# Attention: float32 probabilities against values of four heads in column groups

### What does this kernel compute?

```python
# x: (8, 256, 128), context: (8, 256, 128), H = 16 heads, d = 8
scores = q @ k.T / sqrt(8) (+ bias, mask)      # (256, 256)
p = softmax(scores)                            # over keys
o = p @ v                                      # (256, 8) a head, 128 wide over the heads
x = x + tanh(gate) * (o, or o @ Wo + bo)       # Wo in the second and third layer
```

### Which lines change?

The values are kept as float32, 8 columns, a column of ones and zeros up to 32 columns per head (`vA`), and are now the stationary operand; the float32 probabilities move past them. Four heads (two units `v`) write the four groups of 32 output partitions of one bank, so the result has the head dimension on partitions; ScalarE and VectorE each copy one bank of it to `oT`, and TensorE transposes it back in eight float32 transposes per batch item, for which `SLOTS` has a new entry. VectorE then divides straight from the accumulator. The float16 exponential, the subtraction, the row sums and the three-part split of the values on GpSimd are gone. In the second attention the key-side bias is no longer added by three bf16 matmuls for one head of the pair; VectorE adds it for both heads instead of one, and GpSimd no longer splits it. Some buffers of the last FFN's gates move. The core of the diff:

```diff
-VW = 3 * (DH + 1)
+VW = 32
...
-        vE = sb("vE", [P, NT, H, 3, DH + 1], bf16)
+        vA = sb("vA", [P, NT, H, VW])
         nm = sb("nm", [P, NT, H])
         nmp = sb("nmp", [P, NT, 2, H], bf16)
         nmT = sb("nmT", [P, T], bf16)
-        osum = sb("osum", [P, NT, H, DH + 1])
...
-                    def values(v):
-                        b, j = divmod(v, NK)
-                        if j == 0 and b:
-                            pe.wait_ge(*upto("o_read", a, b))
-                        pe.wait_ge(*upto("p_low", a, v + 1))
-                        if v == 0:
-                            pe.wait_ge(*upto("v_ready", a, 1))
-                        for hh_ in range(HP):
-                            h = HP * j + hh_
-                            for qt in range(2):
-                                for kt in range(2):
-                                    at = hh_ * 2 * S + kt * S + qt * P
-                                    for n, part in enumerate((pH, pL)):
-                                        last = pe.matmul(bank(6 + qt)[:, h * VW:(h + 1) * VW],
-                                                         part[:, v % NPB, at:at + P],
-                                                         vE[:, 2 * b + kt, h].rearrange("p n d -> p (n d)"),
-                                                         start=kt + n == 0, stop=kt + n == 2)
+                    def values(w):
+
+                        b, jj = divmod(w, NK // 2)
+                        pe.wait_ge(*upto("p_ready", a, 2 * w + 2))
+                        if w == 0:
+                            pe.wait_ge(*upto("vf", a, 1))
+                        if b and jj % 2 == 0:
+                            pe.wait_ge(*upto(("oT_act", "oT_dve")[jj // 2], a, b))
+                        for kt in range(2):
+                            for g in range(2 * HP):
+                                at = g % HP * 2 * S + kt * S
+                                last = pe.matmul(ps[32 * g:32 * g + VW, 6 + jj // 2, jj % 2 * S:(jj % 2 + 1) * S],
+                                                 vA[:, 2 * b + kt, 2 * HP * jj + g, :],
+                                                 pT[:, (2 * w + g // HP) % NPB, at:at + S],
+                                                 start=kt == 0, stop=kt == 1)
                         last.then_inc(sem("pv"), 1)
+
+                    def heads_back(s, b):
+
+                        for name in ("oT_act", "oT_dve"):
+                            pe.wait_ge(*upto(name, a, b + 1))
+                        for qt in range(2):
+                            for jj in range(NK // 2):
+                                at = b * S + qt * P
+                                last = pe.transpose(bank(s + qt)[:, jj * P:(jj + 1) * P], oT[:, jj, at:at + P],
+                                                    W["ident"][:])
+                        last.then_inc(sem("back"), 1)
 
...
-                        bias = {0: [], 1: [b1k[:, n, 2 * b:2 * b + 2, :] for n in range(3)],
-                                2: [l2_bias_k[:]]}[a]
+                        bias = [l2_bias_k[:]] if a == 2 else []
                         for hh_ in range(HP):
                             shift = nmT[:, b * S:(b + 1) * S].unsqueeze(1).to_broadcast([P, 2, S])
                             pe.matmul(bank(s + hh_).rearrange("p (t k) -> p t k", t=2),
                                       W["sel_m"][:, HP * j + hh_:HP * j + hh_ + 1].to_broadcast([P, P]), shift,
                                       start=True, stop=False, skip_group_check=True)
 
-                            for part in bias if a != 1 or hh_ == 0 else []:
+                            for part in bias:
                                 pe.matmul(bank(s + hh_), ident_b[:], part.rearrange("p t k -> p (t k)"), start=False,
                                           stop=False, skip_group_check=True)
...
                             scores_for_exp(s, n)
-                            if n >= NPB - 1:
-                                values(n - NPB + 1)
-                    for v in range(2 * NK - NPB + 1, 2 * NK):
-                        values(v)
+                            if n >= 3 and n % 2:
+                                values(n // 2 - 1)
+                    values(NK - 1)
+                    heads_back(2 * (len(SLOTS) % 3), 1)
...
-                            act.wait_ge(*upto("p_low", a, v - NPB + 1))
+                            act.wait_ge(*upto("pv", a, v // 2 - 1))
                         scores = ps[:, s:s + 2, :].rearrange("p n k -> p (n k)")
-                        if HIGH_BY_ACT(a, v):
-                            if v >= NPB:
-                                act.wait_ge(*upto("pv", a, v - NPB + 1))
-                            act.activation(pH[:, v % NPB, :], scores, ACT.Exp)
                         act.activation(pT[:, v % NPB, :], scores, ACT.Exp).then_inc(sem("p_ready"), 1)
+                        if v == 6 or v == 2 * NK - 1:
+                            b = v // NK
+                            act.wait_ge(*upto("pv", a, NK // 2 * b + 2))
+                            act.activation(oT[:, 0:2, b * S:(b + 1) * S], bank(6).rearrange("p (n k) -> p n k", n=2),
+                                           ACT.Copy).then_inc(sem("oT_act"), 1)
...
-                    def row_sum(b):
-
-                        dve.wait_ge(*upto("pv", a, NK * (b + 1)))
-                        for qt in range(2):
-                            ins = dve.tensor_reduce(osum[:, 2 * b + qt], ps[:, 6 + qt, 0:H * VW].rearrange(
-                                "p (h n d) -> p h d n", h=H, n=3), AX.X, ALU.add)
-                        ins.then_inc(sem("o_read"), 1)
-
                     def bias(s, v):
 
                         b = v // NK
                         dve.wait_ge(*upto("s2", 1, v + 1))
-                        dve.tensor_tensor(bank(s + 1).rearrange("p (t k) -> p t k", t=2),
-                                          bank(s + 1).rearrange("p (t k) -> p t k", t=2),
-                                          bfull[:, 2 * b:2 * b + 2, :], ALU.add).then_inc(sem("biased"), 1)
-
-                    def low(v):
-
-                        dve.wait_ge(*upto("p_ready", a, v + 1))
-                        if v >= NPB:
-                            dve.wait_ge(*upto("pv", a, v - NPB + 1))
-                        if not HIGH_BY_ACT(a, v):
-                            step(dve.tensor_copy(pH[:, v % NPB, :], pT[:, v % NPB, :]))
-                        dve.tensor_tensor(pL[:, v % NPB, :], pT[:, v % NPB, :], pH[:, v % NPB, :], ALU.subtract)\
-                           .then_inc(sem("p_low"), 1)
-                        if v == NK + NPB - 3:
-                            row_sum(0)
+                        both = ps[:, s:s + 2, :].rearrange("p g (t k) -> p g t k", t=2)
+                        full = bfull[:, 2 * b:2 * b + 2, :].unsqueeze(1).to_broadcast([P, HP, 2, S])
+                        dve.tensor_tensor(both, both, full, ALU.add).then_inc(sem("biased"), 1)
+
+                    def oT_low(b):
+
+                        dve.wait_ge(*upto("pv", a, NK // 2 * (b + 1)))
+                        dve.tensor_copy(oT[:, 2:4, b * S:(b + 1) * S], bank(7).rearrange("p (n k) -> p n k", n=2))\
+                           .then_inc(sem("oT_dve"), 1)
+
+                    def normalise(s, b):
+
+                        dve.wait_ge(*upto("back", a, b + 1))
+                        heads = ps[:, s:s + 2, :].rearrange("p t (h d) -> p t h d", h=H)
+                        own = rc[:, 2 * b:2 * b + 2, :]
+                        step(dve.reciprocal(own, heads[:, :, :, DH]))
+                        dve.tensor_tensor(att[:, 2 * b:2 * b + 2, :].rearrange("p t (h d) -> p t h d", h=H),
+                                          heads[:, :, :, 0:DH],
+                                          own.unsqueeze(3).to_broadcast([P, 2, H, DH]), ALU.mult)\
+                           .then_inc(sem("att_part"), 1)
 
...
+                        if kind == "back":
+                            normalise(2 * (k % 3), n)
+                        if kind == "exp" and n == NK + 3:
+                            oT_low(0)
+                    oT_low(1)
+                    normalise(2 * (len(SLOTS) % 3), 1)
...
-SLOTS += [("exp", NK - 2), ("shift", 1)] + [("exp", _n) for _n in range(NK - 1, 2 * NK)]
-DVE_LAG = 2
-
-
-def HIGH_BY_ACT(a, v):
-
-    return v < NK or (v % 8 != 3 if a == 1 else v % 3 != 2)
-
+SLOTS += [("exp", NK - 2), ("shift", 1)] + [("exp", _n) for _n in range(NK - 1, NK + 5)]
+SLOTS += [("back", 0)] + [("exp", _n) for _n in range(NK + 5, 2 * NK)]
 
 
```

More of the change, by code:

```diff
@@ L95, in flamingo @@
         bfull = sb("bfull", [P, NT, S])
[L96 to L99, removed]
+        b1 = sb("b1", [P, (E0 + 1) * P])
+        b1q = b1[:, 0:NT * S].bitcast(bf16).rearrange("p (n t k) -> p n t k", n=2, t=NT)
+        wo_sum = b1[:].rearrange("p (e d) -> p e d", d=P)
         qS = sb("qS", [P, NK, T], bf16)
@@ L157, in flamingo @@
```

(76 more changed lines are left out.)

7 lines of the change are left out of this document (2 added, 5 removed).

### Where does the old version spend its time?

How to read it: one execution, slowest core, us unless ns; L and a number is a source line. 1 busy time by engine, 2 the same in 40 slices (tenths; PEclk the granted TensorE clock), 3 DMA queues, 4 the chain that set the end, 5 groups by cost and what they waited for, 6 DMA issues and landing times.

```text
span 2124.0 us, 26949 instructions
## 1 busy us (share of the span) xinstructions
PE 1619.3 (76%) x10628; PEld 809.8 (38%) x10628; DVE 1257.0 (59%) x2499; ACT 933.9 (44%) x1271; POOL 305.2 (14%) x245
## 2 busy tenths in 40 slices
PE   4778947786777993976777897489596789667958
PEld 3346323452235632344123643235312464324522
DVE  2786666544287576753448757574426766766442
ACT  0555444424364552622536535352253653445233
POOL 2060010001306002000122400200021420110003
PEclk9989968886597995987577998699557799778956
DMA  8000000001100000000200000000020000000001
GB/s 289 11 11 1 1 1 1 6 0 72 34 1 10 1 1 1 1 6 5 85 17 1 11 1 1 0 6 1 6 84 17 11 1 1 1 1 6 1 23 71
DMA packets 28972, 42.40 MB, mean 20 GB/s; under 512 B 3696, under 2 KB 18048, under 8 KB 28080
## 3 DMA queue, kind: packets, MB, share of 16 engines
q1 hardware_dynamic: 28832, 40.52, 5.6%
HBM read 38.41 MB, written 2.10 MB: 19 GB/s over the span
## 4 chain that ended last, share of the span: by engine, by line
PE 60%; DVE 24%; ACT 7%; issue 4%; DMA 2%; POOL 2%; SPq 1%; POOLq 0%; DVEq 0%; ACTq 0%
PE ps L514 5%; PE ps L683 5%; DVE nm L989 4%; PE ps L524 4%; PE ps L696 4%; PE ps L369 3%; PE ps L403 3%; PE ps L450 3%; PE ps L608 3%; PE ps L455 3%; DVE rl L1022 3%; PE ps L610 3%; PE ps L597 3%; PE ps L387 3%; DVE hT L1134 2%
## 5 line engine op out<-in xcount | busy, mean ns | idle before, releaser
L989 DVE TENSOR_REDUCE nm<-ps 128x4 f32<-128x1024 f32 x192 | 230.0, 1220 | 71.8 <-PE ps L408 71.5
L238 POOL TENSOR_TENSOR rstd<-vare,mhalf 128x4 f32<-128x4 f32 x40 | 40.4, 1011 | 1495.0 <-DVE vare L938 1457.2
L1022 DVE TENSOR_TENSOR rl<-hT,ex 128x1024 f16<-128x1024 f32 x192 | 232.2, 1219 | 26.1 <-ACT hT L784 25.0
L783 ACT ACTIVATE ex<-ps 128x1024 f16<-128x1024 f32 x164 | 168.1, 1025 | 103.8 <-DVE ps L1011 60.5
L784 ACT ACTIVATE hT<-ps 128x1024 f32<-128x1024 f32 x192 | 194.1, 1026 | 0.2
L1134 DVE SCALAR_TENSOR_TENSOR hT<-ex,rl 128x512 f32<-128x512 f32 x144 | 134.7, 956 | 73.4 <-ACT rl L804 73.3
L514 PE MATMUL ps<-w_l_wo,hT 128*128 128x128 f32 x1152 | 141.6, 284 | 33.1 <-DVE hT L1134 33.1
L514 PEld LDWEIGHTS ps<-w_l_wo,hT 128*128 128x128 f32 x1152 | 140.7, 201 | 49.9 <-DVE hT L1134 39.0
L450 PE MATMUL ps<-nmT,w_sel_m 128*128 128x512 bf16 x384 | 143.4, 402 | 11.2 <-DVE nm L989 6.9
L803 ACT ACTIVATE ex<-ps,l_exp_bias 128x512 f32<-128x512 f32 x144 | 100.9, 701 | 114.0 <-PE ps L524 73.9
L683 PE MATMUL ps<-ex,w_l_w 16*128 16x512 f32 x512 | 123.0, 1047 | 33.3 <-ACT hT L878 28.5
(11 more groups left out here) (285 smaller groups left out, 2830.0 us busy)
## 6 DMA issues: line engine op xcount, KB each, us to landing
b1k<-f_gate_rows SPq DMA_DIRECT2D x24, 256.0 KB
b1q<-f_gate_rows SPq DMA_DIRECT2D x16, 256.0 KB
bfull<-f_gate_rows SPq DMA_DIRECT2D x16, 256.0 KB
w_l_w<-in_l_w SPq DMA_DIRECT2D x3, 1024.0 KB
w_l_wo<-in_l_wo SPq DMA_DIRECT2D x1, 2304.0 KB
w_l_wi<-in_l_wi SPq DMA_DIRECT2D x1, 2304.0 KB
m<-in_mask_q SPq DMA_DIRECT2D x4, 512.0 KB, 3.5
m<-in_mask_k SPq DMA_DIRECT2D x4, 512.0 KB, 3.5
```

Of the source, the lines that this page charges most:

```text
L783: act.activation(pH[:, v % NPB, :], scores, ACT.Exp)
L989: dve.tensor_reduce(nm[:, 2 * b:2 * b + 2, HP * j:HP * j + HP].rearrange("p t g -> p g t"), ps[:, s:s + 2, :].rearrange("p g (t k) -> p g ...
L1022: dve.tensor_tensor(pL[:, v % NPB, :], pT[:, v % NPB, :], pH[:, v % NPB, :], ALU.subtract)\
```

### How long did it take before?

| what | value |
|---|---|
| time, median of 3 | 2125.42 us (2123.57 to 2126.74) |
| the profiled execution's own time | 2125.81 us |
| its span in the profile | 2124.0 us |
| mean granted TensorE clock | 0.799 |
| TensorE busy | 1619.3 us (76%), 10628 matmuls |
| VectorE busy | 1257.0 us (59%) |
| ScalarE busy | 933.9 us (44%) |
| GpSimd busy | 305.2 us (14%) |
| first attention, busy in 87 to 103 us | TensorE 13.74, VectorE 14.64, ScalarE 12.98 |
| second attention, busy in 249 to 265 us | TensorE 15.69, VectorE 14.85, ScalarE 11.76 |
| third attention, busy in 356 to 374 us | TensorE 17.56, VectorE 15.63, ScalarE 14.50 |

### Did it help?

Change in run time: -5.8%.

The kernel takes 2005.6 us (median of four executions, 1994.56 to 2007.85) against 2126.08 us before: a ratio of 0.9423, 95% interval 0.9387 to 0.9459.

A forecast was written before the change was run, and what follows sets the result against it. The gain was taken to depend on each attention's bound: VectorE and ScalarE in the first, TensorE in the second's interleaved part and the third. Savings of 16 us a turn, 62 in all, plus perhaps a few, gave 2060 us, range 2015 to 2100.

The forecast's parts named there:

- less GpSimd work beside the first FFN may add a few: First FFN: reduced GpSimd work beside it may save a few us more, named after the 62 us sum.
- the tail is "even": End of the third attention: row sums and subtraction are traded for evictions and transposes, with no net gain.
- Second attention, forecast 12 us a turn: Second attention: 3 us saved in the interleaved part, 9 us from pair 5 on, without the 5.2 us hole.
- TensorE full: Second attention, interleaved part: TensorE bounds the 3.3 us period; dropping three bias matmuls brings 2.7, 3 us saved.
- First attention, forecast 4 us a turn: First attention, no bias: VectorE and ScalarE bind before, TensorE later at about 1.4 to 1.7 us a pair; 4 us saved.
- Third attention, forecast nothing: Third attention: it keeps its bias matmuls and TensorE already fills it, so nothing is saved.
- TensorE already fills it: Third attention: TensorE is already full there with the bias matmuls kept, hence no gain.
- The values on TensorE: Value matmuls in attention: 0.94 us for two pairs, half the last FFN out-projection's 1.87; TensorE gains nothing on values.
- The way to the other side: Attentions: 256-column matmuls still cost 0.234 us, 90 us lost, about 2150 us; lower clock pushes likewise; slower: 0.11.
- The eight transposes: TensorE in each attention stage: eight f32 transposes, about 1.3 us estimated, paid twice per stage.

### Why was the forecast wrong?

**The measured outcome: two causes.** The kernel got 120 us faster. 84 us of that came in the three attentions, for the most part because ScalarE no longer takes a second exponential and VectorE no longer subtracts: with both operations put back as dead work, whose results nobody reads, the attentions took 893.4 us in four turns, against 883.9 before and 799.9 after. The other 36 us came in the first FFN, where GpSimd's shorter work stopped stretching VectorE's operations, on which TensorE waits: the stage took 347.2 us before and 311.1 after, TensorE's wait on the activation step fell from 33.1 to 6.1 us, and its granted clock in the stage rose from 0.88 to 0.96.

Three runs speak on the cause in the FFN. With exponential and subtraction put back, so that the attention ahead was as long as before, the FFN still took 307.3 us: the shorter attention is not the cause. With GpSimd kept busy by fills that read nothing it took 316.3: GpSimd's being busy is not the cause. With GpSimd's old work put back as dead work it took 352.0 in the traced execution of 2052.4 us; but of four executions (2052.4, 2051.8, 2034.8 and 2003.0 us) one was as short as the kernel after, and it has no trace. So the stretching is shown instruction by instruction, and the 36 us by the stages of before and after; what the same GpSimd work costs in every execution stays open.

**The step that failed: "less GpSimd work beside the first FFN may add a few".** It was left out of the sum, and it was 9.0 us a turn, 36 in all. The profile page of the kernel before had named it: the activation step of that FFN showed a mean of 956 ns at 128x512, with TensorE idle 33.1 us behind it, while a step that runs alone takes about 0.69. The stretched operations could have been seen in one look at VectorE and GpSimd side by side: `gw`, 32 columns, took 2.07 us. For the sum the forecast looked only at the attentions, the stages that the diff edits. Moving the bias addition to VectorE alone, which drops five GpSimd operations, already made this FFN 8.2 us a turn shorter in the traced execution.

**A second step that failed: the tail is "even".** The forecast let row sums and subtraction at the end of an attention cancel against the new copies and transposes. From the last exponential to the next norm's statistics the three attentions took 5.3, 10.0 and 9.9 us a turn before and take 4.8, 8.7 and 8.1 after (means of four turns): 3.8 us a turn, 15 in all.

Which operations suffer beside GpSimd agrees in the main with the Trainium skill, SBUF — State Buffer, section "Who interferes with whom": a VectorE instruction with two inputs in SBUF contends with a GpSimd instruction that reads SBUF, and not with one that only writes. Here four steps `hT<-ex,rl` in a row (two such inputs) took 2.50 us alone, 6.14 beside GpSimd's casts and subtractions and 2.48 beside fills, and `y<-ps,l_gate_bo`, with one operand in the accumulator, stayed at 0.68 beside GpSimd's reading. Not every moment of a reading operation did it: beside the later part of GpSimd's 4.1 us mask operation the step took 0.69. And some VectorE operations with one tensor input were stretched as well: the cast `ixf<-ix` took 0.80 us beside that mask operation and 0.17 alone.

**Second attention, forecast 12 us a turn; measured 13.6.** An attention has sixteen head pairs; up to pair 5 the exponentials alternate with the last maxima. The larger part of the forecast was right in mechanism and size: the eleven pairs from pair 5 on were to take 17 to 18 us instead of 27.0 and took 17.0; the hole of 5.2 us, where the values waited for VectorE's row sums, is gone. In the alternating part the five pairs were to gain 3 us, because they repeated every 3.3 us with "TensorE full"; they gained 1.9 (15.0 to 13.0 us). The 3.3 us was one interval; the five together make 3.0 each. And the exponentials there waited for VectorE's bias addition (8.6 us in those 15), and VectorE, in the kernel before, went from one subtraction to the next without a gap in 2.87 us:

```profile
246.38 1.21 DVE L1022 TENSOR_TENSOR rl<-hT,ex 128x1024 f16<-128x1024 f32 x1
247.52 1.22 DVE L989 TENSOR_REDUCE nm<-ps 128x4 f32<-128x1024 f32 x1
248.65 0.69 DVE L1011 TENSOR_TENSOR ps<-ps,bfull 128x512 f32<-128x512 f32 x1
249.25 1.21 DVE L1022 TENSOR_TENSOR rl<-hT,ex 128x1024 f16<-128x1024 f32 x1
```

The subtraction put back alone cost 51.5 us of the 54.5 that this attention had gained, the exponential alone 37.5. The two overlap, so the costs do not add.

**First attention, forecast 4 us a turn; measured 5.3.** The bound is ScalarE where it takes two exponentials, 1.81 us a pair when they run without a gap, and TensorE, at 1.36, where it takes one: put back alone, the exponential cost 26.3 us of the 21.1 gained and the subtraction 5.4.

**Third attention, forecast nothing; measured 2.1.** "TensorE already fills it" held: from the first exponential to the last it took 31.9 us a turn before and after. 1.8 of the 2.1 us came in the tail, which the forecast had called even.

**The values on TensorE: the right price for the wrong reasons.** 0.94 us for two pairs was forecast and 1.00 measured. The line it came from, the float32 out-projection of the last FFN, eight in 1.87 us, was taken as eight matmuls. It is four: a float32 matmul leaves two records in the trace (1536 records of the new value matmul, L417, for the 768 matmuls of the program). And it was taken at the lower of the two clock levels: the granted clock of that stretch (517 to 555 us) was 0.53, near 1.2 GHz, where the attention runs at 1.00, 2.4 GHz. The two errors cancel, and that is luck. Read rightly, four column-group matmuls of 512 columns take 1.87 us at half clock, so about 0.94 at full clock, and eight of 256 columns the same.

**The way to the other side did not come.** The forecast gave 0.11 to a slower kernel, above all in case a column-group matmul of 256 columns costs what one of 512 does, which would have added 90 us. At 1.00 us for eight of 256 columns the cost follows the columns. A lower granted clock did not come either: its mean rose from 0.80 to 0.83. The eight transposes were put at 1.3 us and take 1.06.

**The sum.** The forecast adds up to 16 us a turn and calls four turns 62; they are 64. The range, 2015 to 2100 us, was built around the attentions alone. With the FFN's 36 us and the tails' 15 in the sum the forecast would have been 2126 - 64 - 36 - 15 = 2011 us; the last 5 are what the exponentials of the first and second attention gave beyond it.

### What carries over to other kernels?

Where GpSimd works beside VectorE, look for small VectorE operations that take far longer than their size; what GpSimd no longer does there can be worth 36 us, in a stage that the diff does not touch, and a wait that it ends gives clock back too. When one operation of a chain is shed from two engines, ask for each stage which of the two bound it: here, of 84 us gained in the attentions, 12 were left with only the exponential back and 25 with only the subtraction back. When a stage returns just what it gained, see whether it does so in the same place: the third attention did not. Before a row is used as a price, read its granted clock and count its records against the program's loop.

### What did the hardware show that was not expected?

- A VectorE operation with both operands in on-chip memory can be stretched by almost the full duration of a GpSimd operation that reads: 0.19 to 2.07 us beside one of 2.12 us, 2.50 to 6.14 us for four steps. Beside nine fills of 1.0 us each nothing was stretched.
- The four scalings `xn<-x,mv,rstd` of a norm, with one tensor input, were stretched too: 1.12 us alone, 2.86 and 3.75 beside GpSimd's key split, before and after alike.
- Beside GpSimd's mask operation (3.6 to 4.1 us, reads int32) a step was stretched near its head, to 1.52 us, and kept 0.68 to 0.69 when it began 1.5 us in or later. The runs do not show why.
- A float32 column-group matmul (128 rows, 32 output columns, 256 moving columns) at full clock has a record of 379 ns, and sixteen such records, eight matmuls, pass in 1.00 us.
- With one exponential or subtraction put back, the first FFN, which these edits do not touch, took 301.2 and 309.7 us instead of 311.1; single turns stood between 75.1 and 78.3. The runs do not show why.
- One execution in four of the kernel with GpSimd's old work (2003.0 against 2034.8 to 2052.4 us) and of the kernel with the bias part alone (2072.1 against 2104.0 to 2109.3) was much shorter, at a higher mean granted clock (0.851 and 0.807 against 0.818 and 0.793 in the traced ones). Neither has a trace, and the cause stays open.
